# Feature products of an audio tower: how many columns each matmul streams, and which operand is held as weights

## The chip, the cores and the metric

The kernel runs on one core of a Trainium2 chip. The metric is the device time of one execution in microseconds. The core has a matmul engine (PE, with PEld for its weight loads), a vector engine (DVE), a scalar engine (ACT), a general engine (POOL) and a queue that issues DMAs (SP). They run their own programs and wait for one another through semaphores.

## The reference, cut to what matters

For each of 8 samples: the 525 highest-scoring tokens of 750 are kept, in order of score; a linear attention with random features is added; then a block with four experts and a softmax attention is added. The change is in the linear attention only:

```python
def softmax_kernel(data, proj, is_query):            # data: heads x tokens x 16, proj: 64 x 16
    data_dash = jnp.einsum('bhsd,md->bhsm', data_normalizer * data, proj)
    diag = 0.5 * data_normalizer ** 2 * jnp.sum(data * data, axis=-1, keepdims=True)
    if is_query:
        stab = jnp.max(data_dash, axis=-1, keepdims=True)         # one per token and head
    else:
        stab = jnp.max(data_dash, axis=(-2, -1), keepdims=True)   # one per head, over all tokens
    return ratio * (jnp.exp(data_dash - diag - stab) + EPS)
```

There are 12 heads of 16 values and 64 features. The products of q and k with `proj` are needed twice: once for the maxima, once, with the shift (minus the maximum, minus `diag`) added, for the exponential.

## The kernel before

**Tiling.** The 525 tokens of a sample are 5 tiles of 105 (TT = 5, TP = 105). q and k lie transposed in `pq` and `pk`: partitions hold the 16 values of a head in bf16 parts (112 rows, SK; 3 more rows for the parts of the shift make 115), then head, then token (525 and one unused column, KP = 526 = 2 x 263).

**Rounds.** A round works on three samples at once: pass C prepares sample c, pass A does the linear attention of sample a, pass B the experts and the softmax attention of sample b. There are 11 rounds; pass A runs in 8 of them, once alone (the first sample) and seven times beside pass B. All engines meet at a barrier between rounds.

**Order.** Each pass is a program that yields due times, and `weave` merges the passes by due time, per engine, when the kernel is built. So the order on each engine is fixed, and an engine that waits holds up everything that stands behind it, of either pass. Due times of pass A are in `AT` (line 95); pass B goes by steps (`PRE + step`).

**The stretch that the change touches**, in PE's order:
- `mq0` to `mq4`: maxima of q. `features` (line 642) makes 12 matmuls per token tile, one per head: the 105 tokens are the weights (a load of 105 columns each time), and the 64 columns of `proj_k` are streamed. DVE reduces the 12 x 64 columns to 12 maxima per token (line 1138). All five use banks 6 and 7 in turn, so the next tile waits for DVE.
- then the rest of pass B's projections, and a wait for the softmax attention's operands (`sk`, `sa`), which go out and back through DRAM by DMA
- `mk0` to `mk4`: the same for k, between pass B's first score products (`first`, line 762, two halves of 263 columns a step, each reduced by DVE, line 1273) and two of its hidden projections (`g4`, `g5`, line 621). `mk0`, `mk2`, `mk4` use banks 4 and 5 (GUESTS), the others 6 and 7.
- `top`: DVE reduces the maxima over the 5 tiles (line 1143), POOL reduces them over the 105 partitions (line 1023); DVE forms the shift in three bf16 parts (lines 1150 to 1160), PE turns it (line 694), ACT copies it out (line 885), SP sends it by six DMAs into rows 112 to 114 of `pq` and `pk` (line 538)
- `fk0` to `fk4`: `features` again with 115 rows; ACT takes the exponential (line 885, from line 936), POOL adds epsilon (line 1028). One pair of banks, so the next tile waits for ACT.
- `fq0` to `fq5`: for q the other way round (line 709): per pair of heads, `proj_k` (64 columns) is the weights for either half of the output partitions, and 263 tokens are streamed, twice. ACT takes the exponential from line 939.
- `ctx` and what follows; beside all of it pass B's steps, from step 29 on with `second` (line 787) and every fourth step `weigh` (line 798).

Of the kernel before, what the change touches and what calls it, by code (L numbers as in the profile page):

```python
# [6 lines left out]
BF16 = mybir.dt.bfloat16  # L7
# [11 lines left out]
W2C = 263  # L19
# [19 lines left out]
TINY = -(2.0 ** -126)  # L39
GH = 4  # L40
# [9 lines left out]
    ["ssT", "ss"] + [f"mq{t}" for t in range(TT)] + [f"mk{t}" for t in range(TT)] + ["shift"]  # L50
# [8 lines left out]
GUESTS = [f"mk{t}" for t in range(0, TT, 2)]  # L59
# [3 lines left out]
def plan(with_a, with_b):  # L63
# [9 lines left out]
    for pair, name in order:  # L73
# [67 lines left out]
def tower(nc, x, tok_w, tok_b, wq, wk, wv, wo, projT, wr, gamma, beta, w1T, b1, w2T, b2, out):  # L141
    ctx = ExitStack()
    with ctx:
        def sb(name, shape, dt=F32):
            return ctx.enter_context(nc.sbuf_tensor(name, shape, dt))
# [26 lines left out]
        proj_k = sb("proj_k", [SK + NPART, M], BF16)  # L172
# [10 lines left out]
        with ExitStack() as inner:  # L183
# [18 lines left out]
            with nc.Block() as block:  # L202
# [14 lines left out]
                def _(sp):  # L217
# [29 lines left out]
                    for i, part in enumerate(PART_B):  # L247
                        sp.dma_start(proj_k[DH * i:DH * (i + 1), :], pj_b[:, part, :]).then_inc(s["pj_out"], 16)
                    sp.wait_ge(s["pj_out"], 16 * len(PART_B))
# [60 lines left out]
                def _(pool):  # L310
# [25 lines left out]
                    link(pool.memset(neg_half[:, :], -0.5))  # L336
                    link(pool.memset(tie[:, :, :], TINY))

# [29 lines left out]
        top = sb("top", [TP, 2, TT, H])  # L368
        top_k = sb("top_k", [TP, 2, H])
# [62 lines left out]
        def bank(name):  # L432
            return FIRST_BANK[jobs[name][0]]
# [24 lines left out]
        def cols(t):  # L458
            return slice(t * TP, (t + 1) * TP)
# [4 lines left out]
        def wide(name):  # L464

            return ps[0:TP, bank(name):bank(name) + 2, :].rearrange("p a c -> p (a c)")[:, 0:H * M]
# [13 lines left out]
        def one_round(c, a, b, d=None, last=False):  # L480
# [4 lines left out]
            with nc.Block() as block:  # L485
# [108 lines left out]
                def _(pe):  # L594
# [47 lines left out]
                    def features(name, src, depth, t):  # L642

                        k = begin(name)
                        for h in range(H):
                            ins = pe.matmul(ps[0:TP, k + h // 8, M * (h % 8):M * (h % 8 + 1)],  # L646
                                            src[0:depth, h, cols(t)], proj_k[0:depth, :], start=True, stop=True)
                        end(ins, name)

                    def pass_a():  # L650
# [30 lines left out]
                        for i, (src, pre) in enumerate(((pq, "mq"), (pk, "mk"))):  # L681
                            for t in range(TT):
                                yield AT[f"{pre}{t}"]
                                if f"{pre}{t}" == GUESTS[0] and with_b:
                                    taken(pe, "g3")
                                if t == 0:
                                    pe.wait_ge(q[("stack_q", "stack_k")[i]], 16 * BLOCKS)
                                features(f"{pre}{t}", src, SK, t)
# [15 lines left out]
                        for p in range(H // 2):  # L704
                            yield AT[f"fq{p}"]
                            k = begin(f"fq{p}")
                            for i in range(2):
                                for j in range(2):
                                    ins = pe.matmul(ps[M * j:M * (j + 1), k + i, 0:W2C], proj_k[:, :],
                                                    pq[:, 2 * p + j, W2C * i:W2C * (i + 1)], start=True, stop=True)  # L710
                            end(ins, f"fq{p}")
# [169 lines left out]
                def _(act):  # L881
# [23 lines left out]
                    def pass_a():  # L905
# [28 lines left out]
                        for t in range(TT):  # L934
                            yield AT[f"fk{t}"]
                            out_of(f"fk{t}", fk[:, t, :], wide(f"fk{t}"), ACT.Exp, DH ** -0.25)
# [71 lines left out]
                def _(pool):  # L1008
# [5 lines left out]
                    def pass_a():  # L1014
# [8 lines left out]
                        pool.partition_all_reduce(top_k[:, 1, :], top_k[:, 0, :], TP, RMAX).then_inc(q["top_all"], 1)  # L1023
# [47 lines left out]
                def _(dve):  # L1071
# [52 lines left out]
                    def pass_a():  # L1124
# [9 lines left out]
                        for i, pre in enumerate(("mq", "mk")):  # L1134
                            for t in range(TT):
                                yield AT[f"{pre}{t}"]
                                filled(dve, f"{pre}{t}")
                                takes(dve.tensor_reduce(top[:, i, t, :],  # L1138
                                                        wide(f"{pre}{t}").rearrange("p (h m) -> p h m", m=M), AX.X,
                                                        ALU.max), f"{pre}{t}")  # L1140
# [5 lines left out]
                        go(dve.scalar_tensor_tensor(out=shift[:, 0, :, :], in0=squares[:, 0, :, :], scalar=-0.25,  # L1146
                                                    in1=top[:, 0, :, :], op0=ALU.mult, op1=ALU.subtract))
# [4 lines left out]
                            in1=top_k[:, 1, :].unsqueeze(1).to_broadcast([TP, TT, H]),  # L1152
# [198 lines left out]
```

## Time and profile before

| | |
|---|---|
| median of 3 runs | 2015.78 us (2013.12 to 2024.49) |
| profiled execution, span from first to last instruction | 2015.4 us |
| mean granted PE clock over the span | 0.763 |
| PE, DVE, ACT, POOL busy | 70%, 52%, 30%, 21% |
| a round with both passes | 218.5 to 225 us (from one start of line 1049 on POOL to the next) |

The profile gives no time of the profiled execution apart from its span; the median lies 0.4 us above that span. The granted clock is either 0.5 (1.2 GHz) or 1.0 (2.4 GHz); a window's figure between the two is a mean over both. Times in the windows and timelines are from the span's start.

### The profile page before, as it was taken

The numbers are of one execution on the slowest core, as the hardware profiler recorded it, in microseconds if no ns is written. First come the engines' busy times: TensorE is split into PE (matmuls) and PEld (weight loads), VectorE is DVE, ScalarE is ACT, GpSimd is POOL, SyncE is SP. The second block draws the span as 40 slices with busy tenths as digits, with TensorE's granted clock in tenths as the row PEclk, the third lists the DMA queues.
The fourth block names the chain that finished last, engine by engine and source line by source line (L and its number), as shares of the span: only waits on it lengthen the run. The fifth ranks groups of instructions, "written<-read, shape, count | busy, mean of one in ns | idle before, by whom it ended". The sixth has DMA issues, their size and how long they took to land. (4 is left out here: it accounts for less than half of the span.)

```text
span 2015.4 us, 25766 instructions
## 1 busy us (share of the span) xinstructions
PE 1413.1 (70%) x9552; PEld 960.6 (48%) x9552; DVE 1048.1 (52%) x3123; ACT 603.2 (30%) x1497; POOL 424.6 (21%) x283
## 2 busy tenths in 40 slices
PE   0005636798768876897859877897769876883697
PEld 0004425555545554655635556555545654553445
DVE  3742083555635662656536663566355563666181
ACT  0001203153314512253314512351315431450244
POOL 4751322211203121301203120401212120310000
PEclk9996557589676977598756977598758966697779
DMA  3615009000640019001730027001910065000500
GB/s 118 162 57 82 9 27 151 11 2 27 102 76 3 28 35 144 2 8 37 113 50 2 27 58 121 2 10 36 141 22 1 27 95 82 3 9 19 81 1 10
DMA packets 84339, 100.32 MB, mean 50 GB/s; under 512 B 12561, under 2 KB 77693, under 8 KB 83366
## 3 DMA queue, kind: packets, MB, share of 16 engines
q1 hardware_dynamic: 78298, 89.16, 25.5%
q0 software_dynamic: 4608, 4.66, 0.8%
q10 hardware_dynamic: 1300, 4.70, 0.6%
q8 instruction: 86, 1.41, 0.3%
q14 instruction: 47, 0.39, 0.1%
HBM read 70.21 MB, written 27.32 MB: 48 GB/s over the span
## 5 line engine op out<-in xcount | busy, mean ns | idle before, releaser
L1273 DVE TENSOR_REDUCE mxh<-ps 105x1 f32<-105x263 f32 x960 | 357.4, 423 | 348.8 <-PE ps L769 343.1
L769 PE MATMUL ps<-sk,sa 112*105 112x263 bf16 x960 | 296.8, 391 | 131.8 <-DMA sk<-part_d 106.6
L984 ACT ACTIVATE pT<-ps 105x263 f32<-105x263 f32 x960 | 306.5, 397 | 195.2 <-PE ps L794 193.0
L769 PEld LDWEIGHTS ps<-sk,sa 112*105 112x105 bf16 x960 | 135.7, 161 | 275.9 <-issue 147.8
L794 PE MATMUL ps<-sa,sk 115*105 115x263 bf16 x960 | 231.0, 316 | 12.4 <-ACT pT L984 6.8
L621 PE MATMUL ps<-yT_nd,w_s 96*128 96x263 f32 (+3 forms) x640 | 205.7, 487 | 19.7 <-ACT gT_w L885 14.9
L1238 DVE SCALAR_TENSOR_TENSOR unread<-fk_nd,pr,tie 105x525 bf16<-105x525 f32 x160 | 180.3, 1194 | 18.8 <-issue 17.4
L611 PE MATMUL ps<-ident,xn 105*96 105x105 f32 x160 | 27.0, 329 | 210.5 <-PEq L1317 177.1
L621 PEld LDWEIGHTS ps<-yT_nd,w_s 96*128 96x128 f32 (+3 forms) x640 | 143.1, 231 | 64.3 <-issue 21.1
L794 PEld LDWEIGHTS ps<-sa,sk 115*105 115x105 bf16 x960 | 124.1, 137 | 89.1 <-ACT pT L984 77.8
L808 PE MATMUL ps<-pT,va 105*32 105x263 f32 x1920 | 141.2, 414 | 5.2 <-ACT pT L984 5.2
L1138 DVE TENSOR_REDUCE top<-ps 105x12 f32<-105x768 f32 x80 | 76.3, 955 | 119.8 <-PE ps L646 118.4
L611 PEld LDWEIGHTS ps<-ident,xn 105*96 105x96 f32 x160 | 20.8, 166 | 217.7 <-issue 207.4
L1011 POOL TENSOR_TENSOR rstd<-var_e,neg_half 105x5 f32<-105x5 f32 x24 | 28.9, 1203 | 440.6 <-DVE var_e L1105 440.5
L646 PE MATMUL ps<-proj_k,pk 112*105 112x64 bf16 (+1 forms) x960 | 96.2, 271 | 33.5 <-DMA pk<-sh_row 29.9
L646 PEld LDWEIGHTS ps<-proj_k,pk 112*105 112x105 bf16 (+1 forms) x960 | 96.9, 204 | 44.0 <-DMA pk<-sh_row 32.1
L1028 POOL TENSOR_SCALAR fk_nd<-fk_nd 105x768 f32<-105x768 f32 x40 | 85.5, 2137 | 120.1 <-ACT fk_nd L885 119.2
L865 PE MATMUL ps<-w2h_s,gT_w 128*105 128x192 f32 x480 | 94.3, 351 | 8.5 <-ACT sa L885 8.5
L1019 POOL TENSOR_TENSOR work<-work 96x526 bf16<-96x526 f32 x32 | 62.1, 1941 | 159.7 <-ACT work L918 159.7
L885 ACT ACTIVATE gT_w<-ps 128x526 f32<-128x526 f32 x48 | 27.5, 609 | 227.5 <-PE ps L621 227.4
L865 PEld LDWEIGHTS ps<-w2h_s,gT_w 128*105 128x105 f32 x480 | 85.8, 187 | 11.1 <-ACT sa L885 9.9
L885 ACT ACTIVATE fk_nd<-ps 105x768 f32<-105x768 f32 (+1 forms) x64 | 47.0, 735 | 134.4 <-PE ps L646 107.7
(155 smaller groups left out, 1816.9 us busy)
## 6 DMA issues: line engine op xcount, KB each, us to landing
pq<-part_d SPq DMA_DIRECT2D x56, 197.2 KB, 6.6
pk<-part_d SPq DMA_DIRECT2D x56, 197.2 KB, 8.5
sa<-part_d SPq DMA_DIRECT2D x56, 197.2 KB, 6.5
sk<-part_d SPq DMA_DIRECT2D x56, 197.2 KB, 7.7
part_d<-work SPq DMA_DIRECT2D x48, 197.2 KB, 6.2
fk_nd<-prob_row SPq DMA_DIRECT2D x8, 861.3 KB, 5.2
part_d<-gT_w SPq DMA_DIRECT2D x24, 197.2 KB, 5.9
part_d<-pT SPq DMA_DIRECT2D x24, 197.2 KB, 8.6
```

Of the source, the lines that this page charges most:

```text
L621: ins = pe.matmul(ps[0:m, k + i, 0:W2C], w[0:kk, g, c0:c0 + m], src[0:kk, g, W2C * i:W2C * (i + 1)], start=(g == 0), stop=(g == 1))
L646: ins = pe.matmul(ps[0:TP, k + h // 8, M * (h % 8):M * (h % 8 + 1)], src[0:depth, h, cols(t)], proj_k[0:depth, :], start=True, stop=True)
L769: pe.matmul(ps[0:TP, a_bank["s1", item], 0:n], sa[0:SK, h, cols(t)], sk[0:SK, h, W2C * half:W2C * half + n], start=True, stop=True).then_i ...
L794: pe.matmul(ps[0:TP, a_bank["s2", 2 * i + half], 0:W2C], sk[:, h, cols(t)], sa[:, h, W2C * half:W2C * (half + 1)], start=True, stop=True). ...
L808: ins = pe.matmul(ps[32 * j:32 * (j + 1), PV_BANK + half, 0:W2C], va[:, t, GH * g + j, :], pT[:, n % 2, j, W2C * half:W2C * (half + 1)], s ...
L865: pe.matmul(ps[0:TP, k, 0:C], gT[:, f, cols(t)], w2h_s[:, f, :], start=(f == 0), stop=False)
L885: takes(act.activation(dst, src, func, scale=scale), name)
L984: act.activation(pT[:, n % 2, i % GH, W2C * half:W2C * (half + 1)], ps[0:TP, a_bank["s2", 2 * i + half], 0:W2C], ACT.Exp, scale=DH ** -0.5 ...
L1028: pool.tensor_scalar(fk[:, t, :], fk[:, t, :], 1e-4, None, ALU.add).then_inc(q["eps_k"], 1)
L1138: takes(dve.tensor_reduce(top[:, i, t, :], wide(f"{pre}{t}").rearrange("p (h m) -> p h m", m=M), AX.X, ALU.max), f"{pre}{t}")
L1238: go(dve.scalar_tensor_tensor(out=place().bitcast(BF16)[:, 0:K], in0=prow[:, :, e], scalar=pr[:, 2, t, e:e + 1], in1=tie[:, t, :], op0=ALU ...
L1273: dve.tensor_reduce(mxh[:, h, t, half:half + 1], ps[0:TP, a_bank["s1", item], 0:W2C - half], AX.X, ALU.max).then_inc(q["s1_free"], 1)
```

## The change

- k's maxima are made by a new function `across`, which `fq` now calls too: per pair of heads, `proj_k`'s 64 columns are the weights of either half of the output partitions and 263 tokens are streamed, twice (the second time from column 262, so that the unused column is not read). 6 jobs `mk0` to `mk5` of 4 matmuls in place of 5 jobs of 12.
- DVE reduces each to one column, 128 partitions x 526 columns; `top` is two small copies that put the heads in their places of `top_k` (128 partitions, filled with a very small number), and POOL reduces over 128 partitions.
- `proj_k` holds the projection twice, side by side, and `features` (for `mq` and `fk`) streams 128 columns for each head. The second 64 are overwritten by the next head's; the 12 heads are laid out 6 to a bank.

```diff
-    ["ssT", "ss"] + [f"mq{t}" for t in range(TT)] + [f"mk{t}" for t in range(TT)] + ["shift"]
+    ["ssT", "ss"] + [f"mq{t}" for t in range(TT)] + [f"mk{p}" for p in range(H // 2)] + ["shift"]
-GUESTS = [f"mk{t}" for t in range(0, TT, 2)]
+GUESTS = [f"mk{p}" for p in range(0, H // 2, 2)]
-        proj_k = sb("proj_k", [SK + NPART, M], BF16)
+        proj_k = sb("proj_k", [SK + NPART, 2 * M], BF16)
+        top_k = sb("top_k", [128, 3, H])
                     for i, part in enumerate(PART_B):
-                        sp.dma_start(proj_k[DH * i:DH * (i + 1), :], pj_b[:, part, :]).then_inc(s["pj_out"], 16)
+                        for j in range(2):
+                            sp.dma_start(proj_k[DH * i:DH * (i + 1), M * j:M * (j + 1)],
+                                         pj_b[:, part, :]).then_inc(s["pj_out"], 16)
+                    link(pool.memset(top_k[:, 1, :], LEAST))
         def wide(name):
-            return ps[0:TP, bank(name):bank(name) + 2, :].rearrange("p a c -> p (a c)")[:, 0:H * M]
+            return ps[0:TP, bank(name):bank(name) + 2, 0:H // 2 * M]
                         for h in range(H):
-                            ins = pe.matmul(ps[0:TP, k + h // 8, M * (h % 8):M * (h % 8 + 1)],
-                                            src[0:depth, h, cols(t)], proj_k[0:depth, :], start=True, stop=True)
+                            i, c0 = h // (H // 2), M * (h % (H // 2))
+                            ins = pe.matmul(ps[0:TP, k + i, c0:c0 + 2 * M], src[0:depth, h, cols(t)],
+                                            proj_k[0:depth, :], start=True, stop=True)
+                    def across(name, src, depth, p, step):
+                        k = begin(name)
+                        for i in range(2):
+                            for j in range(2):
+                                ins = pe.matmul(ps[M * j:M * (j + 1), k + i, 0:W2C], proj_k[0:depth, 0:M],
+                                                src[0:depth, 2 * p + j, step * i:step * i + W2C], start=True, stop=True)
+                        end(ins, name)
+                        for p in range(H // 2):
+                            yield AT[f"mk{p}"]
+                            ...
+                            across(f"mk{p}", pk, SK, p, W2C - 1)
...
-                        pool.partition_all_reduce(top_k[:, 1, :], top_k[:, 0, :], TP, RMAX).then_inc(q["top_all"], 1)
+                        pool.partition_all_reduce(top_k[:, 2, :], top_k[:, 1, :], 128, RMAX).then_inc(q["top_all"], 1)
...
+                        for p in range(H // 2):
+                            yield AT[f"mk{p}"]
+                            filled(dve, f"mk{p}")
+                            takes(dve.tensor_reduce(top_k[:, 0, p:p + 1], halves(f"mk{p}", 128), AX.XY, ALU.max),
+                                  f"mk{p}")
                         yield AT["top"]
-                        taken(dve, f"mk{TT - 1}")
-                        dve.tensor_reduce(top_k[:, 0, :], top[:, 1, :, :].rearrange("p t h -> p h t"), AX.X,
-                                          ALU.max).then_inc(q["top"], 1)
+                        taken(dve, f"mk{H // 2 - 2}")
+                        taken(dve, f"mk{H // 2 - 1}")
+                        for j in range(2):
+                            ins = dve.tensor_copy(
+                                top_k[M * j:M * (j + 1), 1, :].rearrange("p (h j) -> p h j", j=2)[:, :, j],
+                                top_k[M * j:M * (j + 1), 0, 0:H // 2])
+                        ins.then_inc(q["top"], 1)
```

`mk5` gets the due time 24, that of `mk4` and `top`. Due times of everything else stay.

## Rows read from the trace of the kernel before

**Rows 1.** The page: span, PE's busy time, granted clock in 40 slices (tenths)

```profile
span 2015.4 us, 25766 instructions
...
PE 1413.1 (70%) x9552; PEld 960.6 (48%) x9552; DVE 1048.1 (52%) x3123; ACT 603.2 (30%) x1497; POOL 424.6 (21%) x283
...
PEclk9996557589676977598756977598758966697779
```

**Rows 2.** Windows, fifth sample's pass A: PE, PEld, DVE, ACT, POOL busy (x); clock, DMA, GB/s

```profile
1027.20:1042.40 15.20, 14.62 (x76) 11.73 (x77) 8.06 (x16) 0.61 (x1) 0.00 (x0) 0.50 0.00 1
1042.40:1045.80 3.40, 2.12 (x20) 1.21 (x18) 2.30 (x7) 0.61 (x1) 0.43 (x1) 0.96 0.00 0
1049.00:1056.50 7.50, 4.20 (x17) 2.40 (x17) 4.14 (x12) 1.89 (x2) 0.00 (x0) 0.50 0.04 10
1056.50:1069.50 13.00, 12.75 (x89) 10.02 (x89) 9.24 (x29) 4.05 (x5) 8.72 (x5) 0.50 0.01 2
1069.50:1082.40 12.90, 11.89 (x56) 5.88 (x55) 6.55 (x18) 7.79 (x19) 9.67 (x6) 0.50 0.00 0
1082.40:1090.20 7.80, 7.80 (x49) 3.77 (x48) 4.19 (x14) 3.23 (x10) 1.53 (x1) 0.50 0.01 2
1093.90:1099.10 5.20, 4.76 (x38) 2.37 (x37) 3.65 (x10) 2.71 (x9) 0.00 (x0) 1.00 0.00 0
1012.60:1027.20 14.60, 0.00 (x0) 0.00 (x0) 0.00 (x0) 0.55 (x1) 0.00 (x0) 0.50 0.93 118
```

**Rows 3.** Windows from `fk0` to `ctx`, fourth and fifth sample, cut where the clock rises

```profile
833.20:861.80 28.60, 27.40 (x163) 17.13 (x163) 16.42 (x48) 12.38 (x25) 19.92 (x11) 0.50 0.00 1
861.80:875.90 14.10, 13.30 (x104) 6.64 (x102) 10.40 (x31) 8.03 (x25) 0.00 (x0) 1.00 0.01 2
1056.60:1090.20 33.60, 32.40 (x191) 19.64 (x191) 19.98 (x59) 15.06 (x33) 19.92 (x11) 0.50 0.01 1
1090.20:1100.80 10.60, 9.85 (x81) 4.97 (x78) 6.86 (x18) 5.39 (x17) 0.00 (x0) 0.99 0.00 2
```

**Rows 4.** Groups by form: busy us, mean ns of one, idle before

```profile
L1273 DVE TENSOR_REDUCE mxh<-ps 105x1 f32<-105x263 f32 x480 | 205.1, 427 | 348.8 <-PE ps L769 343.1
...
L1138 DVE TENSOR_REDUCE top<-ps 105x12 f32<-105x768 f32 x80 | 76.3, 955 | 119.8 <-PE ps L646 118.4
...
L646 PE MATMUL ps<-proj_k,pk 115*105 115x64 bf16 x480 | 50.7, 276 | 33.5 <-DMA pk<-sh_row 29.9 <-ACT fk_nd L885 3.6
...
L709 PE MATMUL ps<-pq,proj_k 115*64 115x263 bf16 x192 | 31.2, 427 | 9.4 <-ACT work L885 8.5 <-ACT fk_nd L885 0.9
...
L1131 DVE TENSOR_TENSOR work<-ps,work 96x526 f32<-96x526 f32 x32 | 22.4, 701 | 38.3 <-ACT pT L915 38.3
```

**Rows 5.** Timeline, fifth sample: maxima of k beside pass B

```profile
1029.83 3.71 PE L621 MATMUL ps<-yT_nd,w_s 96*128 96x263 f32 x8
...
1033.33 1.25 PE L646 MATMUL ps<-proj_k,pk 112*105 112x64 bf16 x12
...
1037.85 2.04 DVE L1138 TENSOR_REDUCE top<-ps 105x12 f32<-105x768 f32 x2
...
1039.16 3.69 PE L621 MATMUL ps<-yT_nd,w_s 96*128 96x263 f32 x8
...
1042.67 0.76 PE L646 MATMUL ps<-proj_k,pk 112*105 112x64 bf16 x12
...
1044.85 0.43 POOL L1023 PARTITION_ALL_REDUCE top_k<-top_k  x1 [45.48 <-DVE top_k L1143]
```

**Rows 6.** Timeline, fifth sample: the shift turned, and `fk0` after its DMAs

```profile
1049.08 0.63 PE L694 MATMUL ps<-ident_b,sh_p 105*72 105x105 bf16 x5 [2.37 <-DVE sh_p L1160]
...
1056.57 1.29 PE L646 MATMUL ps<-proj_k,pk 115*105 115x64 bf16 x12 [3.29 <-DMA pk<-sh_row]
```

**Rows 7.** Timeline, first sample (pass A alone): the five `mk`, then `top`

```profile
184.95 5.94 PE L646 MATMUL ps<-proj_k,pk 112*105 112x64 bf16 x60
...
191.92 0.25 DVE L1143 TENSOR_REDUCE top_k<-top 105x12 f32<-105x60 f32 x1
```

More of the change, by code:

```diff
@@ L39 @@
 TINY = -(2.0 ** -126)
+LEAST = -3.0e38
 GH = 4
@@ L247, in _ @@
                     for i, part in enumerate(PART_B):
-                        sp.dma_start(proj_k[DH * i:DH * (i + 1), :], pj_b[:, part, :]).then_inc(s["pj_out"], 16)
-                    sp.wait_ge(s["pj_out"], 16 * len(PART_B))
+                        for j in range(2):
+                            sp.dma_start(proj_k[DH * i:DH * (i + 1), M * j:M * (j + 1)],
+                                         pj_b[:, part, :]).then_inc(s["pj_out"], 16)
+                    sp.wait_ge(s["pj_out"], 2 * 16 * len(PART_B))
                     sp.wait_ge(s["w_in"], 16 * LOADS)
@@ L367, in tower @@
         squares = sb("squares", [TP, 2, TT, H])
-        top = sb("top", [TP, 2, TT, H])
-        top_k = sb("top_k", [TP, 2, H])
+        top = sb("top", [TP, TT, H])
         shift = sb("shift", [TP, 2, TT, H])
@@ L679, in pass_a @@
                         end(ins, "ss")
[L681 to L684, printed above, removed]
+                        for t in range(TT):
+                            yield AT[f"mq{t}"]
+                            if t == 0:
+                                pe.wait_ge(q["stack_q"], 16 * BLOCKS)
+                            features(f"mq{t}", pq, SK, t)
+                        for p in range(H // 2):
+                            yield AT[f"mk{p}"]
+                            if p == 0:
+                                if with_b:
                                     taken(pe, "g3")
-                                if t == 0:
-                                    pe.wait_ge(q[("stack_q", "stack_k")[i]], 16 * BLOCKS)
-                                features(f"{pre}{t}", src, SK, t)
+                                pe.wait_ge(q["stack_k"], 16 * BLOCKS)
+                            across(f"mk{p}", pk, SK, p, W2C - 1)
                         yield AT["shift"]
@@ L705, in pass_a @@
                             yield AT[f"fq{p}"]
[L706 to L711, printed above, removed]
+                            across(f"fq{p}", pq, SK + NPART, p, W2C)
                         yield AT["ctx"]
@@ L935, in pass_a @@
                             yield AT[f"fk{t}"]
-                            out_of(f"fk{t}", fk[:, t, :], wide(f"fk{t}"), ACT.Exp, DH ** -0.25)
+                            out_of(f"fk{t}", split2(fk[:, t, :]), wide(f"fk{t}"), ACT.Exp, DH ** -0.25)
                         for p in range(H // 2):
@@ L1132, in pass_a @@
                                                         split2(part[i][:, 0, g, :]), ALU.subtract), name)
[L1134 to L1140, printed above, removed]
@@ L1141, in pass_a @@
-                        yield AT["top"]
-                        taken(dve, f"mk{TT - 1}")
-                        dve.tensor_reduce(top_k[:, 0, :], top[:, 1, :, :].rearrange("p t h -> p h t"), AX.X,
-                                          ALU.max).then_inc(q["top"], 1)
+                        for t in range(TT):
+                            yield AT[f"mq{t}"]
+                            filled(dve, f"mq{t}")
+                            takes(dve.tensor_reduce(split2(top[:, t, :]),
+                                                    wide(f"mq{t}").rearrange("p a (h m) -> p a h m", m=M), AX.X,
+                                                    ALU.max), f"mq{t}")
@@ L1146, in pass_a @@
+                        ins.then_inc(q["top"], 1)
                         go(dve.scalar_tensor_tensor(out=shift[:, 0, :, :], in0=squares[:, 0, :, :], scalar=-0.25,
-                                                    in1=top[:, 0, :, :], op0=ALU.mult, op1=ALU.subtract))
+                                                    in1=top[:, :, :], op0=ALU.mult, op1=ALU.subtract))
                         yield AT["shift"]
@@ L1151, in pass_a @@
                             out=shift[:, 1, :, :], in0=squares[:, 1, :, :], scalar=-0.25,
-                            in1=top_k[:, 1, :].unsqueeze(1).to_broadcast([TP, TT, H]),
+                            in1=top_k[0:TP, 2, :].unsqueeze(1).to_broadcast([TP, TT, H]),
                             op0=ALU.mult, op1=ALU.subtract))
```

2 rows, old and new, of the table AT are left out of this document.

## The prediction

> **What bounds the kernel now.** I read the page first. Over the span of 2015.4 us PE is 70% busy, DVE 52%, and the clock line swings between 5 and 9 tenths [rows 1]: PE is the fullest engine, and for much of the time it has half its clock. Then I cut the fifth sample's pass A, one of seven that run beside pass B, into windows. Of 14.6 us no compute engine does more than 0.55: PE waits for the operands of the softmax attention, at 0.93 of the DMA engines' time. From there to 1042.4 PE is busy 14.62 of 15.2 us at clock 0.50. While the shift travels by DMA (1049.0 to 1056.5) PE does 4.20 of 7.5 us. Then come the k features (12.75 of 13.0 us), the q features (11.89 of 12.9) and pass B's steps (7.80 of 7.8), still at 0.50 [rows 2]. So from `fk0` on PE is the bound, at 1.2 GHz; DVE, second, has 19.98 us of work in those 33.6 us, ACT 15.06 [rows 3]. PE's order is fixed, so what it saves or loses there moves all that follows, to the barrier.
>
> The same stretch in two rounds gives a price for the clock. In the fourth sample `fk0` to `ctx` is 28.6 us at 0.50 and 14.1 at 1.00, together 42.7; in the fifth 33.6 at 0.50 and 10.6 at 0.99, together 44.2 [rows 3]. The rise came 5.0 us earlier and the stretch is 1.5 us shorter: 0.3 us for each us of low clock that goes.
>
> **k's maxima: fewer, wider matmuls.** Before, a tile is 12 matmuls; one occupies PE for 1.05 us (1.25 less some 0.2 until the last one's result is there) [rows 5], that is 88 to 96 ns each, set by the load of 105 columns and not by the 64 streamed. Five make 5.3 to 5.8 us. After, a job is the shape of the q features, on 112 rows: a 263-column matmul takes 427 ns of latency [rows 4] and streams for 263 / 1.2 GHz = 0.22 us; the two halves of the output partitions go side by side, so a job holds PE for 0.44 us, six for 2.6 us. PE is relieved of about 3 us at 1.2 GHz.
> DVE before: 5 x 0.955 [rows 4] + 0.25 [rows 7] = 5.0 us. After: a reduce over 526 columns of PSUM. The line from 263 columns (427 ns) to 768 (955) gives 0.70, and line 1131's subtraction over 526 takes 0.701 [rows 4]; six are 4.2, and two copies of six columns at 0.15 each make 4.5 us. No row shows a reduce over two free axes; 0.55 (526 columns at that line's slope, without its start) to 0.96 (the 768-column one) bound it, so DVE's sum moves by -1.4 to +1.0 us.
> What reaches the end is the start of POOL's reduce, 1044.85. From the end of g4 (1033.33) on: `mk0` on PE to 1033.8; DVE then has `mk0` to `mk3` and the six reduces of steps 3 to 5, 4 x 0.70 + 6 x 0.35 = 4.9 us, to about 1039; PE must wait for step 4's freed banks (two banks only) until 1037.3 before it can start g5 of 3.5 us, now 1.9 us earlier than 1039.16. g5 ends at 1040.8, `mk4` and `mk5` 0.9 later, DVE follows with 0.2 + 2 x 0.70 + 0.3: POOL starts near 1043.2, 1.6 us earlier than now. That the reduce covers 128 partitions instead of 105 I take as nothing (0.43 us in [rows 5], DVE has four steps' reduces queued ahead of its result); without that cover it is at most the 0.43 again. Behind POOL's reduce the chain to `fk0` is the same work (line 694, the copy, six DMAs [rows 6]), so 1.6 us pass through. Where the full clock comes before g5, which the denser stream makes more frequent, g5's 3.5 us halve; DVE then ends it, and I add 0.5 as a mean: **-2.1 us a round** (bounds: 0, if DVE's reduce is the long one, to -4).
>
> **128 columns where 64 would do.** In `fk` at 1.2 GHz a matmul now streams 107 ns, more than the 96 of its load. The turn of the shift, five matmuls of 105 columns in 0.63 us with the last one's latency in it [rows 6], shows that load and stream lie side by side. So a tile costs 12 x 11 ns + 53 ns for the last one's extra columns = +0.18 us. At 2.4 GHz a tile took 0.76 us for 12 [rows 5], about 50 ns each; 128 columns are 53, so +0.06. If loads did not overlap at all, it would be +0.64 a tile (12 x 53 ns); I take 0.18, since the row with the nearest shape shows overlap. For `mq` in the seven rounds I take nothing: PE waits for the DMA behind it for 14.6 us [rows 2], against 5 x 0.64 at the very worst, and the projections that feed that DMA stand ahead of `mq0` in every engine's order. Without that cover it would be 0.9 us a round.
> In the Trainium skill, page "TensorE: Matmul & The Clock Gate", section "Back-to-back issue gap", a stream of load and matmul pairs takes about 81 ns a pair at 128 columns and full clock. By that a warm tile would cost 0.4 us more instead of 0.06; the row shows 50 ns at 64 columns and nothing at 128. Over 40 `fk` tiles that is at most 14 us, and the forecast would read 1976.
>
> **What the wider stream may do to the clock.** The clock is what is dear here: 33.6 us of nearly full PE at 0.50 [rows 3]. What was PE doing when the level rose? Through the wide float matmuls of g5 (263 columns, one behind the other, 1039.16 on) and just after them, at 1042.4, the level is 0.96 [rows 2, 5]; it rose in step with the `weigh` matmuls and pass B's 263-column pairs near 1090 [rows 2]. It did not rise through five `fk` tiles, though PE counts as busy for 12.75 of 13.0 us: there each 12 matmuls stream 64 columns for 53 ns out of 96, so the array idles nearly half of a tile while its weights load. With 128 columns the same tile streams without a gap, and between the tiles stand 4 to 6 of pass B's 263-column matmuls. The first two tiles with their steps, 5.4 us from `fk0`, then look like g5 and not like now. I expect the rise there: some 4.7 us after `fk0` in place of 28.6 to 33.6. It must also hold: behind the rise near 1090 work of the same kind (pairs of 263 columns, a `weigh` each fourth step) kept 1.00 with PE 4.76 of 5.2 us busy [rows 2], and the q features add wide matmuls to it.
> Price: 29 us of low clock at 0.3 is -8.7. Piece by piece it is less: `weigh` and four steps take 5.2 us at full clock [rows 2] against about 6.1, so -1.5 over the 7.8 us; the q features are tied to ACT (7.79 busy of 12.9) with waits in between, about a fifth, -2.5; the three later k tiles give up half of PE's 1.15 each, -1.7. Sum -5.7. DVE's 19.98 us of work are the floor: no more than -13.6. I take **-6.5**, and +0.3 for the tiles before the rise.
>
> **Sum.** Seven rounds: 7 x (-2.1 - 6.5 + 0.3) = -58 us. First sample, alone: `mk` from 184.95 to 192.17 is 7.2 us [rows 7], after it 6 x 0.70 + 1.5 = 5.7 or so, -1.3; ten single-buffered `mq` and `fk` tiles at +0.18, +1.8; no rise, as PE waits for DVE or ACT half the time. +0.5. The seven more DMAs and the memset at the start lie beside POOL's scatter of the tokens, before any pass; uncovered they would come once, not in every round. From the profiled span of 2015.4 that is 1958, and the median is 0.4 above the span. Rounds differ by up to 6.6 us with where the clock happens to change, and all of mine assume the same good stretch, so I round against the change: **1963 us**, own range 1942 to 1988.
>
> **Rivals.**
> 1. The clock rises but does not hold through the q features, where PE waits for ACT (9.4 us in all before line 709 [rows 4]), or rises only in some rounds. Then about half of the 6.5 stays: 7 x (-2.1 - 3 + 0.5) = -32, 1984. For it: PE has much slack at full clock there. Against: the rows behind 1093.9. Chance 0.16.
> 2. No rise in `fk` at all; the low level lasts to 1090. Left are -2.1 and five tiles at +0.18: 7 x (-1.2) + 0.5 = -8, 2007; with 1.0 for `mk`, 2014. For it: PE was already busy in this stretch and it did not help. Chance 0.12.
>  The Trainium skill's same page, section "Why this matters for your kernels", asks only that TensorE be kept busy without gaps. By that rule the stretch of [rows 3] would be at full clock already, and 128 columns could bring nothing: this rival. The granted 0.50 at 32.40 of 33.6 us busy speaks against reading it by the busy row.
> 3. Slower: the load of the next 105 columns waits for the 128 streamed, as both need the array, so a pair takes 96 + 53 ns. Place: `fk` in eight rounds and `mq` in the first, 45 tiles x 0.64 = +29; the array then idles as before, so no rise; k's maxima give back 7 x 2.1: +14, 2030. It decides from +0.35 a tile. Against: [rows 6]. Chance 0.06.
> 4. The change does not do what it says: `mk` now ends on DVE, because the two-axis reduce takes 0.96, so that only the clock counts: 7 x (0 - 6.2) = -43, 1972, inside the first case.
>
> **Chances and range.** Forecast 0.66. Apart from no change I can tell 0.5%, 10 us. Faster is the forecast and rival 1, 0.81 (0.01 goes to what I don't see). Same is rival 2, 0.12. Slower is rival 3 and that 0.01, 0.07. The range goes from 1942 to 2005: it leaves out rivals 2 and 3 nearly whole and a little below.
>
> **What would show it.** Right: `fk` rows of 128 columns at 1.29 to 1.5 us per 12 while cold; clock 1.00 from 3 to 8 us behind `fk0` until `ctx` in most of seven rounds, `fk0` to `ctx` about 37 to 39 us; the line of 526-column reduces at 0.70; POOL's reduce 16 us behind the first step in place of 17.6. Wrong: the window from `fk0` still at 0.50 (rival 2), a second fall in the q features (rival 1), tiles of 1.8 us (rival 3). The forecast falls too if a wait takes the gain back, for one that of `second` for its rows, which come by DMA and have less time on the way once the steps before them run faster.

## The result, and the profile after

The changed kernel takes **1958.05 us** (median of 4 runs, 1953.46 to 1962.37) against 2014.45 us of the kernel before in the same comparison (4 runs, 2007.49 to 2024.49): ratio 0.9708, 95% interval 0.9662 to 0.9753. The forecast was 1963 us. The profiled execution took 1957.75 us with a span of 1956.0, against a span of 2015.4 before; its mean granted clock is 0.820, before 0.763.

The page of the changed kernel, the rows that answer to [rows 1]:

```profile
span 1956.0 us, 25222 instructions
...
PE 1335.3 (68%) x9264; PEld 889.6 (45%) x9264; DVE 1046.3 (53%) x3139; ACT 597.7 (31%) x1497; POOL 425.6 (22%) x284
...
PEclk9997557699768987698669977898769966896789
```

PE has 288 matmuls fewer and 78 us less busy time; DVE, ACT and POOL have the same work as before within 6 us. The shares do not say where the 59 us went. The windows of the fifth sample's pass A do (the columns are those of [rows 2]; the cuts are step 0, POOL's reduce, `fk0`, the clock's rise, `ctx`, and 1050.0 for the later part alone):

```profile
998.20:1014.60 16.40, 15.48 (x56) 8.85 (x56) 8.61 (x21) 1.22 (x2) 0.00 (x0) 0.50 0.00 1
1014.60:1026.50 11.90, 5.71 (x22) 3.10 (x22) 8.25 (x27) 1.89 (x2) 0.43 (x1) 0.50 0.03 6
1026.50:1031.80 5.30, 5.30 (x35) 4.42 (x35) 2.85 (x8) 1.62 (x2) 2.23 (x2) 0.50 0.00 0
1031.80:1039.00 7.20, 5.96 (x60) 3.92 (x59) 6.71 (x23) 2.43 (x3) 6.32 (x3) 1.00 0.01 4
1031.80:1063.90 32.10, 28.30 (x234) 15.17 (x234) 23.96 (x70) 18.02 (x48) 17.69 (x10) 1.00 0.01 2
1050.00:1063.90 13.90, 13.09 (x105) 6.52 (x105) 10.23 (x30) 7.68 (x25) 0.86 (x1) 1.00 0.01 2
```

Before, `fk0` was followed by 33.6 us at 0.50 and 10.6 at 0.99 [rows 3]. Now it is followed by 5.3 us at 0.50 and 32.1 at 1.00. PE was busy for all of those 5.3 us (5.30), and right behind the rise DVE is the fullest engine (6.71 of 7.2): the bound changes hands there. The timeline of the changed kernel answers to [rows 5 to 7]: start, length, engine, line, what, times; in brackets the idle time before, and what ended it. The first two rows are of the first sample, the others of the fifth:

```profile
189.37 0.65 PE L660 MATMUL ps<-pk,proj_k 112*64 112x263 bf16 x4
...
205.05 1.52 PE L651 MATMUL ps<-proj_k,pk 115*105 115x128 bf16 x12 [6.93 <-DMA pk<-sh_row]
...
1000.72 3.71 PE L625 MATMUL ps<-yT_nd,w_s 96*128 96x263 f32 x8
...
1004.37 0.65 PE L660 MATMUL ps<-pk,proj_k 112*64 112x263 bf16 x4
...
1008.38 3.71 PE L625 MATMUL ps<-yT_nd,w_s 96*128 96x263 f32 x8
...
1012.03 1.09 PE L660 MATMUL ps<-pk,proj_k 112*64 112x263 bf16 x8
...
1012.72 1.32 DVE L1156 TENSOR_REDUCE top_k<-ps 128x1 f32<-128x526 f32 x2 [3.09 <-PE ps L660]
...
1014.14 0.35 DVE L1162 COPY top_k<-top_k 64x6 f32<-64x6 f32 x2
...
1014.63 0.43 POOL L1036 PARTITION_ALL_REDUCE top_k<-top_k  x1 [39.75 <-DVE top_k L1162]
...
1018.98 0.63 PE L712 MATMUL ps<-ident_b,sh_p 105*72 105x105 bf16 x5 [2.37 <-DVE sh_p L1181]
...
1026.46 1.52 PE L651 MATMUL ps<-proj_k,pk 115*105 115x128 bf16 x12 [3.28 <-DMA pk<-sh_row]
...
1029.32 1.49 PE L651 MATMUL ps<-proj_k,pk 115*105 115x128 bf16 x12
...
1032.05 0.83 PE L651 MATMUL ps<-proj_k,pk 115*105 115x128 bf16 x12
...
1036.78 0.88 PE L651 MATMUL ps<-proj_k,pk 115*105 115x128 bf16 x12 [0.23 <-ACT fk_nd L898]
```

One `mk` job is 0.65 us and a second one behind it adds 0.44 (1.09 less 0.65): the 0.44 us a job that was forecast. An `fk` tile takes 1.49 to 1.52 us at 0.50 and 0.83 to 0.88 at 1.00. The groups by form of the changed kernel, against [rows 4]:

```profile
L651 PE MATMUL ps<-proj_k,pk 115*105 115x128 bf16 x480 | 47.7, 269 | 34.9 <-DMA pk<-sh_row 29.9 <-ACT fk_nd L898 5.0
...
L1150 DVE TENSOR_REDUCE top<-ps 105x12 f32<-105x768 f32 x40 | 38.2, 955 | 71.9 <-PE ps L651 71.9
...
L1156 DVE TENSOR_REDUCE top_k<-ps 128x1 f32<-128x526 f32 x48 | 32.2, 700 | 40.9 <-PE ps L660 40.5
...
L660 PE MATMUL ps<-pq,proj_k 115*64 115x263 bf16 x192 | 21.5, 306 | 11.1 <-ACT work L898 10.2 <-ACT fk_nd L898 0.9
...
L1162 DVE COPY top_k<-top_k 64x6 f32<-64x6 f32 x16 | 2.7, 166 | 0.9
```

The q features are not changed, yet their matmuls fell from 31.2 to 21.5 us busy (427 to 306 ns each): that is the clock alone. `fk` streams twice the columns and is busy for less (47.7 us, before 50.7).

**The balance by stage.** Each stretch is the difference of the start times of two instructions, the mean of the seven rounds that run beside pass B. Step 0 is pass B's first matmul behind the softmax attention's DMA.

| stretch | before | after | times 7 |
|---|---|---|---|
| step 0 to POOL's reduce | 17.64 | 15.48 | -15.1 |
| POOL's reduce to `fk0` | 11.70 | 11.83 | +0.9 |
| `fk0` to `ctx` | 43.60 (42.7 to 44.2) | 37.53 (37.4 to 38.2) | -42.5 |
| `ctx` to the next round's step 0 | | | -6 |
| up to the first round | 280.9 | 284.4 | +3.4 (once) |

The last two lines are scatter for the most part. Of the +3.4, 2.9 lie before PE's first matmul (146.5, now 149.4), which begins anywhere from 145.2 to 148.5 in the kernels below, and at 145.9 in the changed kernel run once more (`e10_changed_again`). The stretch from `ctx` to the next step 0 has two pieces, divided by the start of `base_b` on POOL. They move from kernel to kernel below without a pattern, between 71.1 and 72.4 and between 74.9 and 77.4 us a round in the mean. Over seven rounds that is more than the -6, and it is why I read a kernel by its stretches and not by its span alone.

### The profile page after: what moved, and what is told of

The parts are those of the page before. It is cut to its first block and busy times, and to the rows that moved or that the text cites. A ratio compares the mean times of both kernels' runs of the same rounds, so it can differ in the third digit from the quotient of the medians.

```text
span 1956.0 us, 25222 instructions
## 1 busy us (share of the span) xinstructions
PE 1335.3 (68%) x9264; PEld 889.6 (45%) x9264; DVE 1046.3 (53%) x3139; ACT 597.7 (31%) x1497; POOL 425.6 (22%) x284
## 5 line engine op out<-in xcount | busy, mean ns | idle before, releaser
L782 PE MATMUL ps<-sk,sa 112*105 112x263 bf16 x960 | 272.3, 351 | 140.9 <-DMA sk<-part_d 103.9
L782 PEld LDWEIGHTS ps<-sk,sa 112*105 112x105 bf16 x960 | 123.6, 144 | 284.8 <-DVE mxh L1294 141.1
L807 PE MATMUL ps<-sa,sk 115*105 115x263 bf16 x960 | 214.5, 295 | 12.4 <-ACT pT L997 6.8
L625 PE MATMUL ps<-yT_nd,w_s 96*128 96x263 f32 (+3 forms) x640 | 200.7, 478 | 15.3 <-ACT gT_w L898 10.6
L807 PEld LDWEIGHTS ps<-sa,sk 115*105 115x105 bf16 x960 | 113.5, 127 | 88.7 <-ACT pT L997 79.5
L821 PE MATMUL ps<-pT,va 105*32 105x263 f32 x1920 | 131.6, 391 | 5.1 <-ACT pT L997 5.1
L878 PEld LDWEIGHTS ps<-w2h_s,gT_w 128*105 128x105 f32 x480 | 82.6, 180 | 10.6 <-ACT sa L898 9.9
L898 ACT ACT_TABLE_LOAD x16 | 20.5, 1283 | 201.8 <-PEq L1338 149.4
L1150 DVE TENSOR_REDUCE top<-ps 105x12 f32<-105x768 f32 x40 | 38.2, 955 | 71.9 <-PE ps L651 71.9
L350 POOL DMA_INDIRECT sorted_x<-xs,target x48 | 64.5, 1343 | 51.2 <-issue 44.3
```

What stands on the lines that cost most here:

```text
L350: pool.indirect_dma_start(sorted_x, bass.IndirectOffsetOnAxis(ap=target[:, b, t:t + 1], axis=0), xs[:, b, t, :], None).then_inc(scattered, 16)
L625: ins = pe.matmul(ps[0:m, k + i, 0:W2C], w[0:kk, g, c0:c0 + m], src[0:kk, g, W2C * i:W2C * (i + 1)], start=(g == 0), stop=(g == 1))
L782: pe.matmul(ps[0:TP, a_bank["s1", item], 0:n], sa[0:SK, h, cols(t)], sk[0:SK, h, W2C * half:W2C * half + n], start=True, stop=True).then_i ...
L807: pe.matmul(ps[0:TP, a_bank["s2", 2 * i + half], 0:W2C], sk[:, h, cols(t)], sa[:, h, W2C * half:W2C * (half + 1)], start=True, stop=True). ...
L821: ins = pe.matmul(ps[32 * j:32 * (j + 1), PV_BANK + half, 0:W2C], va[:, t, GH * g + j, :], pT[:, n % 2, j, W2C * half:W2C * (half + 1)], s ...
L878: pe.matmul(ps[0:TP, k, 0:C], gT[:, f, cols(t)], w2h_s[:, f, :], start=(f == 0), stop=False)
```

## The experiments

The theory: `fk`'s 128 columns bring the clock's early rise and with it some 42 us, k's maxima bring 10 to 15, `mq`'s width nothing. All the kernels are the changed one with the edit shown, but `e2_wide_only`, which is the kernel before with the other half of the change. Where 64 columns are asked for, `features` is given a width:

```diff
-                    def features(name, src, depth, t):
+                    def features(name, src, depth, t, m=2 * M):
...
-                            ins = pe.matmul(ps[0:TP, k + i, c0:c0 + 2 * M], ..., proj_k[0:depth, :], ...)
+                            ins = pe.matmul(ps[0:TP, k + i, c0:c0 + m], ..., proj_k[0:depth, 0:m], ...)
```

### k's maxima alone

```diff
+                            features(f"mq{t}", pq, SK, t, M)
...
+                            features(f"fk{t}", pk, SK + NPART, t, M)
```

> The changed kernel with 64 streamed columns in mq and fk; only k's maxima are made the new way. Theory (the wide stream in fk brings the clock up, some 6.1 us a round; the new maxima give 2.1 us a round on their own): seven rounds x 2.1 = 15 us faster than before, near 2000; fk0 to ctx stays at 42.7 to 44.2 us at clock 0.50, the first step to POOL's reduce near 15.5. Rival (the new maxima move or thicken the work so that the clock rises, and the 128 columns are idle cost): near 1955, fk0 to ctx near 37.4.

Measured: 1997.33 us, ratio 0.9931 (0.9896 to 0.9966), 15 us below the kernel before beside it (2012.01); by the ratio it is 14. Step 0 to POOL's reduce is 15.94 us, `fk0` to `ctx` 43.34. Windows of its fifth sample, from `fk0` to the rise and on to `ctx`:

```profile
1042.50:1072.30 29.80, 28.60 (x168) 17.85 (x168) 17.41 (x50) 13.15 (x28) 19.94 (x11) 0.50 0.01 1
1072.30:1085.40 13.10, 12.36 (x101) 6.16 (x100) 9.43 (x28) 7.33 (x23) 0.00 (x0) 1.00 0.01 2
```

With 64 columns the level stays at 0.50 for 29.8 us, although `mk` is the new one: neither the new maxima nor the layout of six heads to a bank, which this kernel has too, brings the early rise; what is left is the width. k's maxima are worth some 2.0 us a round.

### The wider features alone

The kernel before, with the projection held twice and, in `features`:

```diff
+                        m = M if name.startswith("mk") else 2 * M
...
+                            i, c0 = h // (H // 2), M * (h % (H // 2))
+                            ins = pe.matmul(ps[0:TP, k + i, c0:c0 + m], src[0:depth, h, cols(t)],
+                                            proj_k[0:depth, 0:m], start=True, stop=True)
```

> The kernel before with 128 streamed columns in mq and fk; k's maxima as before, 64 columns. Theory: 7 x 6.1 = 43 us faster than before less 2 to 3 us in the first sample, near 1974; fk0 to ctx near 37.4, the first step to POOL's reduce at 17.6 as before. Rival (the new maxima bring the clock up): no faster than before, 2014 to 2022.

Measured: 1970.29 us, ratio 0.9814 (0.9731 to 0.9898). Step 0 to POOL's reduce is 17.88 us as before, `fk0` to `ctx` 38.99 in the mean, but spread from 37.4 to 42.2. In four of seven rounds the clock fell again after its early rise. Windows of the round with 42.2:

```profile
1036.00:1040.60 4.60, 4.59 (x33) 4.08 (x34) 2.12 (x6) 1.02 (x2) 2.12 (x1) 0.50 0.00 0
1040.60:1050.80 10.20, 8.61 (x75) 5.23 (x73) 9.24 (x28) 4.28 (x8) 8.60 (x6) 1.00 0.01 3
1050.80:1067.90 17.10, 16.39 (x89) 7.97 (x88) 8.59 (x25) 9.55 (x26) 9.21 (x6) 0.50 0.01 1
1067.90:1078.20 10.30, 9.55 (x73) 4.85 (x73) 6.82 (x18) 5.35 (x16) 0.00 (x0) 1.00 0.01 2
```

The level rises and falls again, as rival 1 has it, but that is rarer than rival 1 would need. In the second window PE is busy for only 8.61 of 10.2 us, DVE for 9.24, and the fall follows. Three of these rounds have a fall at another place too, 21.7 to 22.2 us after `fk0`, in the q features; the next section shows one. The two halves of the change add up: ratios 0.9931 and 0.9814 make 0.9746 as a product, the whole has 0.9708 (0.9662 to 0.9753).

### Which of the two widths

`fk` alone at 128 columns, and `mq` alone:

```diff
+                            features(f"mq{t}", pq, SK, t, M)
...
+                            features(f"fk{t}", pk, SK + NPART, t, 2 * M)
```

> The changed kernel with 64 streamed columns in mq, 128 in fk. Theory (mq's products lie ahead of a DMA wait in seven rounds, so their width costs only in the first sample, 5 x 0.23 us): 1957, within 3 us of the changed kernel. Rival (mq's wide stream keeps the clock up through the projections that feed the DMAs, and so brings the wait's end forward): 5 to 15 us slower than the changed kernel, and the stretch from line 1062 on POOL to the first step longer than 77 us.

Measured: 1953.70 us, ratio 0.9705 (0.9638 to 0.9771), `fk0` to `ctx` 37.52 (37.0 to 38.6): all of the change's gain. In the round of 38.6 the level was low from 20.8 to 24.2 us after `fk0`. Windows just before that fall and of the low stretch:

```profile
1685.20:1688.60 3.40, 2.45 (x21) 1.23 (x18) 1.56 (x5) 2.61 (x9) 3.24 (x3) 0.99 0.00 0
1688.60:1692.00 3.40, 3.40 (x23) 1.70 (x24) 0.86 (x3) 1.27 (x3) 3.18 (x3) 0.51 0.02 5
```

And the same place of the changed kernel's third sample, where the level held:

```profile
618.80:622.20 3.40, 2.44 (x19) 1.29 (x18) 1.56 (x5) 2.61 (x8) 3.16 (x4) 1.00 0.01 2
622.20:625.60 3.40, 3.19 (x29) 1.52 (x28) 2.40 (x7) 2.08 (x7) 2.99 (x2) 1.00 0.00 0
```

This is the place that rival 1 named: PE's longest wait before the fall is one of 0.8 us for ACT's `work`, in the q features. PE is busy for 2.45 us in the one round and 2.44 in the other, and the other engines agree as closely; one lost the level and the other kept it. So the busy rows alone do not tell where the level falls.

```diff
+                            features(f"mq{t}", pq, SK, t, 2 * M)
...
+                            features(f"fk{t}", pk, SK + NPART, t, M)
```

> The changed kernel with 128 columns in mq and 64 in fk. Theory (fk's width carries the gain, mq's is idle cost): as with the maxima alone plus 5 x 0.23 us in the first sample, near 1998; fk0 to ctx 42 to 44 us. Rival (width in mq helps as well, through a longer stretch of full clock before the DMA wait): 1985 to 1993.

Measured: 2002.58 us, ratio 0.9961 (0.9929 to 0.9994), which overlaps the interval of k's maxima alone; `fk0` to `ctx` 42.94 (40.5 to 44.1). In the seven rounds `mq`'s width brings nothing and costs nothing that these runs can tell.

### 96 columns in `fk`

A width between the two, with `mq` at 64:

```diff
+                            features(f"fk{t}", pk, SK + NPART, t, 3 * M // 2)
```

> The changed kernel with 64 columns in mq and 96 in fk: the stream of 80 ns at 1.2 GHz is shorter than the 96 ns from one matmul to the next, so the array still pauses a little. Theory (the share of a tile in which the array streams is what lets the clock rise): between the two, fk0 to ctx at 37 us in some rounds and 42 to 44 in others, time 1955 to 1985. Rival (any stream wider than 64 does, or the layout of six heads to a bank does it): 1950 to 1957 with all rounds at 37. Other rival (the width must cover the load): 1997 as with the maxima alone.

Measured: 1967.72 us, ratio 0.9816 (0.9769 to 0.9863). Six rounds have 36.8 to 37.5 us from `fk0` to `ctx`, as good as with 128 columns, that of the fifth sample has 42.5. Windows of it:

```profile
1028.70:1032.40 3.70, 3.66 (x30) 3.18 (x31) 2.08 (x6) 0.81 (x1) 1.40 (x1) 0.50 0.00 0
1032.40:1035.80 3.40, 2.35 (x24) 1.58 (x22) 2.83 (x11) 1.62 (x2) 2.93 (x3) 0.99 0.00 0
1035.80:1056.30 20.50, 19.38 (x110) 10.74 (x110) 11.24 (x31) 9.97 (x22) 15.61 (x9) 0.50 0.01 2
1056.30:1071.20 14.90, 13.92 (x109) 7.02 (x105) 10.74 (x31) 8.05 (x24) 0.00 (x0) 1.00 0.01 2
```

The level rose after 3.7 us, fell 3.4 us later behind a stretch in which PE did 2.35 of 3.4 us, and came back 20.5 us after that. The profiled span is 1961.7, level with the others, but the median is 14 us above `e3_fk_wide`'s: in the executions without a profile such rounds may be more frequent. Their mean granted clock fits that: 0.791 to 0.799, against 0.806 in the profiled execution, while the other three of `e3_fk_wide` have 0.817 to 0.823 against 0.812. Where in a round the low level lies in them no run shows.

### Raising the clock before `fk0`, with 64 columns

If only the level at `fk0` mattered, narrow tiles would do. 14 matmuls of 263 columns stand ahead of `fk0` in the seven rounds; nobody reads them, `fk0` overwrites them, and PE waits there for the shift's DMAs:

```diff
+                                if with_b:
+                                    k = begin("fk0")
+                                    for _ in range(14):
+                                        pe.matmul(ps[0:TP, k, 0:W2C], pk[0:SK, 0, cols(0)], pk[0:SK, 0, 0:W2C],
+                                                  start=True, stop=True)
```

> The new maxima and 64 columns everywhere, but 14 matmuls of 263 columns whose results nobody reads stand in the idle 3.3 us before fk0 (where PE waits for the shift's DMAs) in the seven rounds. Theory (what pays is the clock level, not the width as such): the level is 1.00 when fk0 starts or within 4 us; if 64-column tiles keep it there, fk0 to ctx is 36 to 38 us and the time 1955 to 1965; if they let it fall again, fk0 to ctx is about 41 and the time near 1985. Rival (the width itself matters, for instance through a faster tile): fk0 to ctx stays at 44, time near 2000 as with the maxima alone.

Measured: 1982.61 us, ratio 0.9862 (0.9786 to 0.9938); `fk0` to `ctx` 42.65 (41.7 to 43.4). Windows of its fifth sample from `fk0` on, then the timeline there:

```profile
1028.80:1035.10 6.30, 4.91 (x50) 3.42 (x50) 5.11 (x16) 2.43 (x3) 4.38 (x3) 1.00 0.01 3
1035.10:1055.60 20.50, 19.39 (x110) 10.75 (x109) 11.19 (x31) 9.96 (x22) 15.55 (x9) 0.50 0.01 2
1055.60:1070.50 14.90, 13.92 (x109) 7.02 (x105) 10.79 (x31) 8.03 (x24) 0.00 (x0) 1.00 0.00 1
```

```profile
1025.34 3.19 PE L723 MATMUL ps<-pk 112*105 112x263 bf16 x14
...
1028.83 0.79 PE L651 MATMUL ps<-proj_k,pk 115*105 115x64 bf16 x12 [0.30 <-DMA pk<-sh_row]
...
1036.31 1.25 PE L651 MATMUL ps<-proj_k,pk 115*105 115x64 bf16 x12
```

`fk0` starts at 1.00 (12 matmuls in 0.79 us), and 6.3 us later the level is gone (1.25 us a tile) until the pairs behind the q features bring it back. In four of the seven rounds the level was up at `fk0`, and in all four it fell, 2.3 to 6.3 us after it. A full clock at the start does not last over the narrow tiles.

### The same fill, with 128 columns

```diff
+                            features(f"fk{t}", pk, SK + NPART, t, 2 * M if with_b else M)
```

> The changed kernel with 64 columns in mq and, in the first sample alone, in fk, and with 14 matmuls of 263 columns that nobody reads in the idle stretch before fk0 of the seven rounds. Theory (a dense stretch brings the clock up, the 128-column tiles then keep it): the level is 1.00 from fk0 in about half of the rounds and stays, fk0 to ctx 35.5 to 37.4 us, time 1945 to 1953; the narrow fk of the first sample gives 1.2 us of it. Rival (what the fill gives is lost again, as it was with 64-column tiles): fk0 to ctx at 37.4, time 1954.

Measured: 1966.50 us, ratio 0.9768 (0.9709 to 0.9827), `fk0` to `ctx` 38.55 (37.0 to 43.8). No gain over the changed kernel, and here I missed. In five rounds the level is up before `fk0`, but in four of them it is low again from 6.3 to 6.8 us after `fk0` until 9.7 to 10.2, and in the other it is gone after 6.1 and comes back after 33.4: that round took 43.8 us. At full clock PE gets ahead of DVE and waits for it, and then the level falls. Where nothing else goes wrong (three rounds) `fk0` to `ctx` is 37.04 to 37.06 us, 0.4 less than in most rounds of the changed kernel: what five microseconds earlier bring, the fall takes back nearly whole. Two rounds fell a second time in the q features (38.6 and 39.2 us).

### A fill ahead of step 0

PE idles for 14.6 us while the softmax attention's operands travel by DMA [rows 2], and then does its wide float matmuls (g4, g5) cold, that is at 0.50. 24 unread matmuls go there, behind the arrival of an earlier DMA; `mq` and the first sample have 64 columns, `fk` 128 in the rounds:

```diff
+                                if with_a:
+                                    pe.wait_ge(away_sem[3][2], 16)
+                                    for _ in range(24):
+                                        pe.matmul(ps[0:TP, 0, 0:W2C], pq[0:SK, 0, cols(0)], pq[0:SK, 0, 0:W2C],
+                                                  start=True, stop=True)
```

> The changed kernel with 64 columns in mq and, in the first sample, in fk, and only the 24 matmuls ahead of the first step. Theory: first step to POOL's reduce 13.7 in most of seven rounds, fk0 to ctx unchanged at 37.4: 1935 to 1945. Rival: no rise or no gain, 1952 to 1956.

Measured: 1935.44 us, ratio 0.9659 (0.9585 to 0.9732). Step 0 to POOL's reduce takes 12.70 us in the mean, 11.6 in five rounds and 15.3 in two. Windows of its fifth sample, the fill and then step 0 to POOL's reduce, and the timeline:

```profile
980.60:986.50 5.90, 5.33 (x25) 5.00 (x26) 0.00 (x0) 0.00 (x0) 0.00 (x0) 0.53 0.67 94
986.50:998.10 11.60, 9.36 (x56) 5.31 (x56) 8.65 (x21) 1.22 (x2) 0.02 (x1) 1.00 0.00 0
```

```profile
981.17 5.28 PE L851 MATMUL ps<-pq 112*105 112x263 bf16 x24 [7.07 <-DMA part_d<-pT]
...
988.62 1.94 PE L625 MATMUL ps<-yT_nd,w_s 96*128 96x263 f32 x8
...
993.84 1.95 PE L625 MATMUL ps<-yT_nd,w_s 96*128 96x263 f32 x8
...
998.08 0.43 POOL L1041 PARTITION_ALL_REDUCE top_k<-top_k  x1 [35.09 <-DVE top_k L1167]
```

g4 and g5 take 1.94 us each instead of 3.71. The mechanism is the one I had in mind, and its size was more: 4.8 us in a round where it works (16.4 in the changed kernel's fifth sample, 11.6 here), since the steps beside g4 and g5 run faster too.

### Both fills

The two edits together, 14 matmuls ahead of `fk0` and 24 ahead of step 0.

> As the run before, with 24 more such matmuls ahead of the first step, from the moment the last part of k has landed in DRAM (some 6 us before the operands are back). Theory (the stretch of k's maxima is bound by PE at 1.2 GHz up to the hidden projections): the level is 1.00 at the first step in most rounds, first step to POOL's reduce 13.7 in place of 16.4 us, seven times -2.7: 1927 to 1937. Rival (the level falls again before it pays, or DVE is the bound there): 15 to 16.4 us, time 1945 to 1953.

Measured: 1936.06 us, ratio 0.968 (0.9606 to 0.9755). The first stretch is 12.42 us, `fk0` to `ctx` 37.81 (36.2 to 39.2). In the mean the fill ahead of `fk0` adds nothing to the other one. Two of its rounds show what it could give: there the level was up from before `fk0` to `ctx` without a fall, and the stretch took 36.21 us, 1.2 less than the 37.41 of most rounds of the changed kernel.

### The changed kernel and the fill ahead of step 0, side by side

Both once more, unaltered and in one comparison. The second also has the narrow `mq` and the first sample's narrow `fk`.

> The changed kernel once more, beside the next one on the same chip: 0.971 of before, near 1955.

Measured: 1955.52 us, ratio 0.9739 (0.9688 to 0.9791).

> The changed kernel with 64 columns in mq and in the first sample's fk, and 24 matmuls of 263 columns that nobody reads ahead of the first step of the seven rounds. It gained 4.8 us a round between the first step and POOL's reduce. Theory: 0.96 of before, near 1935, and 15 to 25 us faster than the changed kernel on the same chip. Rival (the difference was one chip's): within 5 us of it.

Measured: 1939.51 us, ratio 0.9669 (0.9612 to 0.9726). The intervals of the two ratios overlap (both carry the scatter of the kernel before), but the medians on one chip are 16 us apart, five of the six executions with the fill (the sixth took 1954.53) are faster than every one without it (1950.06 the fastest), and the earlier run of the same kernel gave 1935.44. The profiled spans are 1954.2 and 1927.1, with 16.30 and 12.79 us from step 0 to POOL's reduce: 7 x 3.5 = 25 of the 27 us between the spans. This is the version that beats both kernels. The medians show 16 and the profiled spans 27 because the profiled execution happened to be the fastest of its six (1928.84, the median 1939.51), while that of the changed kernel is at its median (1955.96). The slowest of the six also has the lowest clock (0.817, the fastest 0.836); a fill that works in fewer rounds of some executions would do it, which no profile shows.

## Why the prediction was right

The forecast was right in its mechanism and nearly in its size: 1963 forecast, 1958 measured. The sum itself had given 1958, and the 5 us on top were caution; the seven rounds' sum of -58 stands against -56.7 for the three stretches from step 0 to `ctx` in the table above.

1. **The rise behind `fk0`.** Forecast 4.7 us after it and held to `ctx`. The seven rounds rose after 4.3 to 6.4 us (before: 28.6 to 33.9). Six held; in one it was low again from 7.8 to 11.2 us after `fk0`, and that round took 38.2 us. The term was -6.5 + 0.3 = -6.2 a round; measured -6.07, and -5.8 between `e1_mk_only` (43.34) and `e3_fk_wide` (37.52), which differ in nothing but `fk`'s width. Of the prices given for it, the 0.3 us for each us of low clock, read from two rounds, was too high: 26.3 us of low clock a round went (32.0 on the average before, 5.7 now), at some 0.24 each (6.07 and the 0.3 for the dearer tiles). The sum of pieces, -5.7, and the -6.5 taken were closer. The reading behind it, that an array which waits for weights does not count as working, fits the runs: the same tiles at 64 columns don't raise the clock (`e1_mk_only`) and don't keep it (`e4_fill64`), and 96 or 128 columns do both in most rounds. What the runs vary is the width of the stream; that the array's idle time during the load is what decides remains the explanation that fits, and no run here measures it directly.
2. **Load and stream side by side.** Forecast +0.18 a cold tile; measured +0.20 to +0.23 (1.49 and 1.52 against 1.29). At full clock +0.06; measured +0.07 to +0.12 (0.83 and 0.88 against 0.76). Rival 3 would have shown 1.8. The 81 ns a pair of the Trainium skill, page "TensorE: Matmul & The Clock Gate", section "Back-to-back issue gap", would make a warm tile about 0.97 us (12 x 81 ns); the trace has 0.83 for 12 with the last one's latency in it, so 69 ns a pair at the most, with loads of 105 columns. The measurement decides: the forecast without the page's figure was the better one.
3. **k's maxima.** Forecast -2.1 a round, of which 1.6 for a cold round and 0.5 as a mean for rounds where the full clock comes before g5. Measured -2.16 in the changed kernel. Over it and the five other runs with the new `mk` and no fill, which have 15.94, 15.81, 16.30, 15.97 and 16.20 us, the mean is 15.95: -1.7; the time of `e1_mk_only` gives -2.0. So the 1.6 was right: a round at 0.50 throughout takes 16.45 us where it took 18.06. Its make-up was not quite: g5 starts 7.66 us behind g4 instead of 9.33 [rows 5], 1.7 earlier where 1.9 was forecast, and from g5 to POOL it is 6.25 us against 6.18 in such a round before (the 5.69 of [rows 5] has the level up from 1042.7 on), so the two reduces and two copies cost hardly more there than one tile's reduce and `top` did. The 0.5 was a little generous: full clock before g5 (13.7 us) came in two of seven rounds here, and in one or none of each of the other five runs, so some 0.5 us a round of the -2.16 is luck. The two-axis reduce took the 0.70 us that was worked out from the line of [rows 4] (rival 4 wanted 0.96), the copies 0.166 instead of 0.15, and POOL's reduce over 128 partitions the same 0.43.
4. **POOL's reduce to `fk0`**, taken as the same work: +0.13 a round, 0.9 in all, not forecast and small.
5. **`mq` at no cost in the rounds.** Two kernels that differ only in it (`e1_mk_only` and `e9_mq_wide`) can't be told apart. The cover named, the wait of 14.6 us for the DMA, is right.
6. **First sample.** Forecast +0.5 in all. From PE's first matmul to the first round it is 135.0 against 134.4 us, +0.6, but the changed kernel run once more has 133.9, so the runs can't tell it from nothing. The `fk` stretch there costs +1.2 (19.06, now 20.23); `mk` with its `top` gives back 1.3 (7.2, now 5.9), as forecast.
7. **The rivals.** Rival 1's fall is real: it happened in one of seven rounds here and in four of seven of `e2_wide_only`, where it cost up to 5 us a round. It has two places: in the k tiles, where PE waits for DVE, and in the q features, where it waits for ACT, which is the one that rival 1 named (`e3_fk_wide`). Whether a fall is likelier with the old `mk`, or seven rounds are too few to say, is not settled. Rival 2, and the rule put beside it, fell: the Trainium skill's page "TensorE: Matmul & The Clock Gate", section "Why this matters for your kernels", asks for a TensorE kept busy, and by the busy row `e1_mk_only`, with 28.60 of 29.8 us busy at 0.50, should have run at full clock.

## What to carry to other kernels

Read the granted clock beside PE's busy row, not instead of it: a stretch that is 96% busy at 0.50 may be a stretch of short streams behind long weight loads. There the columns streamed for one load are the thing to change; streaming columns that nobody needs cost 0.2 us a tile here and gave back 6 us a round. And where PE has an idle stretch ahead of wide work, unread matmuls in it bring that work at the higher level without a cost seen here, but only if what follows can keep the level.

## What the runs showed that I had not expected

- Full clock at `fk0` is worth little if the work behind it cannot hold it: up in four rounds of `e4_fill64`, it was gone 2 to 6 us later in all four, and with 128 columns it fell too (`e5_fill_fk`), where three rounds took 37.05 us against 37.41 with a rise 5 us after `fk0`. Held to `ctx`, as in two rounds of `e6_fill_both`, it gave 36.21.
- A faster PE waits more, and some falls stand behind such waits: PE busy 8.61 of 10.2 us with DVE at 9.24, 2.35 of 3.4 with DVE at 2.83. That the waits cause the falls is argued, not shown. In the changed kernel's fifth sample DVE was fuller in the same way (6.71 of 7.2 us, PE 5.96) and the level held; and the falls 20 to 22 us after `fk0`, in twelve rounds of seven runs, stand behind stretches in which DVE is not the fuller engine (DVE 1.5 to 1.9 of 3.4 us, PE 2.45).
- The fill ahead of step 0 takes 4.8 us from its stretch, of which g4 and g5 give 3.5 (2 x 1.77, from 3.71 to 1.94 each): the steps beside them gain the other 1.3.
